# Slot positions of VectorE's work in a chunk, layer-norm application on ScalarE, and later tail steps on TensorE

**Profiler page.** The page is one execution under the profiler, slowest core; times in us unless marked ns, Lnnn a source line. Parts: engine busy times, 40 slices in busy tenths (PEclk is TensorE's granted clock), DMA queues, the critical chain, the costliest instruction groups (busy, mean ns, idle before and its releaser), DMA issues.

```text
span 1448.5 us, 25523 instructions
## 1 busy us (share of the span) xinstructions
PE 1256.0 (87%) x6928; PEld 714.8 (49%) x6929; DVE 1101.1 (76%) x2157; ACT 1035.3 (71%) x980; POOL 975.9 (67%) x949
## 2 busy tenths in 40 slices
PE   0998999789979997999799979997999859999970
PEld 0344444344434443444344434443444459999960
DVE  7879697969796978797788878886876555555549
ACT  0996889588959895988689778967898335555540
POOL 1677648774878477848784877587667158887870
PEclk9999999999999999999999999998999969999995
DMA  9635242523252334323432423242262113333339
GB/s 263 158 78 140 58 114 65 136 65 93 66 134 63 98 86 114 85 76 89 111 85 77 117 83 92 71 121 78 56 188 79 24 46 97 97 93 87 90 88 322
DMA packets 178978, 147.92 MB, mean 102 GB/s; under 512 B 85080, under 2 KB 157152, under 8 KB 178912
## 3 DMA queue, kind: packets, MB, share of 16 engines
q1 hardware_dynamic: 145376, 91.56, 23.7%
q0 software_dynamic: 25088, 51.50, 12.5%
q10 hardware_dynamic: 8448, 4.20, 1.0%
HBM read 97.80 MB, written 32.59 MB: 90 GB/s over the span
## 4 chain that ended last, share of the span: by engine, by line
PE 33%; DVE 27%; issue 24%; ACT 5%; SPq 4%; POOL 3%; DMA 2%; DVEq 1%; POOLq 0%; ACTq 0%
PE slot L1113 25%; PE slot L1211 4%; DVE agg L806 4%; DVE onehot L796 3%; ACT onehot L571 3%; DVE shared L712 2%; DVE shared L700 2%; POOL pair_rows L552 2%; ACT onehot L579 2%; DVE halves L742 1%; SPq L405 1%; DVE onehot L1091 1%; DVE found L717 1%; DVE onehot L1096 1%; SPq L409 1%
## 5 line engine op out<-in xcount | busy, mean ns | idle before, releaser
L1113 PE MATMUL slot<-onehot,xparts 128*128 128x512 f16 x4352 | 970.8, 384 | 49.5 <-DVE onehot L796 49.0
L500 POOL DMA_INDIRECT near<-feat,nb_row x512 | 628.2, 1227 | 315.2 <-issue 156.1
L1113 PEld LDWEIGHTS slot<-onehot,xparts 128*128 128x128 f16 x4352 | 429.3, 99 | 558.6 <-issue 73.7
L579 ACT ACTIVATE onehot<-onehot,one 128x2048 f16<-128x2048 f16 x224 | 434.7, 1988 | 0.0
L806 DVE TENSOR_TENSOR agg<-slot,agg 128x512 f32<-128x512 f32 x256 | 175.4, 685 | 154.6 <-PE slot L1113 153.2
L571 ACT ACTIVATE onehot<-shared,slot_bias 128x2048 f16<-128x2048 f16 x112 | 217.7, 1991 | 38.0 <-PE slot L1113 26.2
L571 ACT ACTIVATE onehot<-rank_t,slot_bias 128x2048 f16<-128x2048 f16 x112 | 217.6, 1990 | 26.3 <-PE slot L1113 26.1
L511 POOL DMA_INDIRECT dispatched<-pay,pos_i x128 | 164.4, 1284 | 78.2 <-DVEq L902 39.5
L552 POOL DMA_INDIRECT pair_rows<-onehot,pair_i x144 | 142.9, 992 | 35.9 <-POOL pair_i L543 23.9
L1211 PE MATMUL slot<-onehot,xs 128*128 128x128 f32 x1152 | 157.1, 280 | 2.6 <-DVE xs L1048 2.4
L707 DVE TENSOR_TENSOR_SCAN shared<-shared 128x1024 f16<-128x1024 f16 x64 | 146.6, 2291 | 2.2
(11 more groups left out here) (141 smaller groups left out, 947.2 us busy)
## 6 DMA issues: line engine op xcount, KB each, us to landing
adj_in<-in_adj SPq DMA_DIRECT2D x64, 512.0 KB, 4.0
onehot<-dispatched SPq DMA_DIRECT2D x144, 64.5 KB
near<-feat,nb_row POOLq DMA_INDIRECT x512, 3.0
shared<-pair_rows SPq DMA_DIRECT2D x16, 512.0 KB, 6.0
xin<-in_x SPq DMA_DIRECT2D x8, 512.0 KB, 3.9
feat<-fill SPq DMA_DIRECT2D x4, 1024.0 KB
feat<-xs SPq DMA_DIRECT2D x8, 512.0 KB, 3.2
shared<-in_L_ffn_w SPq DMA_DIRECT2D x2, 2048.0 KB, 12.7
```

What stands on the lines that cost most here:

```text
L500: pool.indirect_dma_start(out=near[:, i, c, :], out_offset=None, in_=feat[:, :], in_offset=bass.IndirectOffsetOnAxis(ap=nb_row[:, h, i, c: ...
L579: last = act.activation(part, part, ACT.Relu, bias=one[:, 0:1], scale=-1.0)
L1113: last = pe.matmul(bank[r][:, :], xparts[:, h, j, part_, :], onehot[:, r, j * CH:(j + 1) * CH], start=(j == 0 and part_ == 0), stop=(j == ...
```

**Old kernel.**

- time, median of 3 (range): 1450.34 us (1449.03 to 1451.09)
- profiled execution, own time / span: 1450.21 us / 1448.5 us
- TensorE busy: 1256.0 us (87%)
- VectorE busy: 1101.1 us (76%)
- ScalarE busy: 1035.3 us (71%)
- GpSimd busy: 975.9 us (67%)
- mean granted clock of TensorE: 0.96 of full
- stretch 60 to 1080 us: `agg` maximum, one (VectorE): 685 ns
- one compare for a one-hot (VectorE): 1,226 ns
- count scan over 1024 columns, one: 2,291 ns
- lookup (find index), one: 1,219 ns
- layer norm 1 applied to one tile (VectorE) / layer norm 2: 364 ns / 351 ns

**Task.**

```python
x = x + _L0_gnn_ref(adj, _layernorm(x), W, b)
x = x + _L0_ffn_ref(_layernorm(x), gate_w, gate_b, w1, w2, w3)

# _L0_gnn_ref: the first S = 25 neighbours of each node
scores = jnp.where(A != 0, -jnp.arange(N), -jnp.inf)
vals, idx = jax.lax.top_k(scores, S)
valid = vals > -jnp.inf
feats = jnp.where(valid[..., None], X[idx], -jnp.inf)   # gathered per graph
agg = feats.max(axis=2)
agg = jnp.where((degree <= S)[..., None], jnp.maximum(agg, 0.0), agg)
out = relu(concatenate([X, agg]) @ W + b)

# _L0_ffn_ref: top-2 of 16 experts
probs = softmax(x @ gate_w + gate_b)
expert_out = (silu(x @ w1[e]) * (x @ w2[e])) @ w3[e]
out = sum over the two best e of expert_out * normalised prob
```

**Patch.** The slot numbers at which VectorE, ScalarE and TensorE do the preparation and tail steps are new. On VectorE the compare for the one-hot three slots ahead now stands first in a slot, ahead of everything else. ScalarE makes the one-hots of 6 slots instead of 7, VectorE those of 11. ScalarE applies both layer norms, as scale times input plus bias, with VectorE computing the bias as minus mean times scale; both copies of a `pay` row are written by one ScalarE activation with a broadcast input, where VectorE wrote the first and ScalarE copied the second. GpSimd scatters the `pay` rows of a graph after two of the next chunk's gathers instead of three. TensorE's tail steps stand 1 to 5 slots later. The tail of the last chunk uses the same new functions.

```diff
     AHEAD = 3
-    ACT_SLOTS = (1, 3, 6, 8, 11, 13, 16)
+    ACT_SLOTS = (1, 4, 7, 10, 13, 16)
     assert 0 not in ACT_SLOTS
     ACT_N, DVE_N = len(ACT_SLOTS), S - len(ACT_SLOTS)
-    REDUCED = (3, 7, 11, 15)
-    MEMBER_AT, FIND_AT, ROWS_AT = (0, 2, 4, 6), (1, 3, 5, 7), 8
-    PAY_AT, LOGIT_AT = (5, 8), (8, 11)
+
+    COUNT_AT, FIND_AT, ROWS_AT = (0, 2, 5, 10), (1, 3, 7, 11), 12
+    REDUCED = (4, 9, 12, 15)
+    MERGE_AT, GNN_AT = 3, 6
+    ROOT2_AT, SCALE2_AT, PAY_AT, X2_AT, LOGIT_AT, LOGITS_AT = 7, (8, 10), (9, 12), (10, 13), (12, 15), (12, 16)
+    LN1_AT, ROOT1_AT, SCALE1_AT, XS_AT, HI_AT, LO_AT = 8, 9, 10, 11, 12, 14
+    ROUTE_AT, POSITIONS_AT = 13, 16
...
             def store_features(b):
-                sp.wait_ge(s_ln1, LN1 * (b + 1))
+                sp.wait_ge(s_xs, b + 1)
                 sp.dma_start(feat[ds(b * FEAT, N), :].rearrange("(t p) c -> p t c", p=P), xs[:, :, :])\
                     .then_inc(s_feat, 16)
...
                         gather(k, h, i)
-                    for i in range(CT - 1):
-                        gather(k + 1, 1, i)
+                    gather(k + 1, 1, 0)
+                    gather(k + 1, 1, 1)
                     if fin:
                         scatter(b - 1)
-                    gather(k + 1, 1, CT - 1)
+                    gather(k + 1, 1, 2)
                     if fin:
                         pool.wait_ge(s_scat, 16 * 2 * NB * b)
                         pool.sem_inc(s_sent, 1)
+                    gather(k + 1, 1, 3)
             assert n[0] == N_CONST
             pool.wait_ge(s_absent, 16 * (B * N // FILL + 1))
...
+            def apply1(k, b):
+
+                act.wait_ge(s_ln1, LN1 * (b + 1))
+                wait(act, s_xt, k - 1)
+                wait(act, s_parts, k)
+                wait(act, s_feat, 16 * b)
+                for t in range(NB):
+                    last = act.activation(xs[:, t, :], xin[:, t, :], ACT.Identity, bias=std1[:, 3, t:t + 1],
+                                          scale=std1[:, 2, t:t + 1])
+                last.then_inc(s_xs, 1)
+
             def hi_part(k, b):
-                act.wait_ge(s_ln1, LN1 * (b + 1))
+                act.wait_ge(s_xs, b + 1)
                 wait(act, s_slot, S * (k - 1))
                 act.activation(xparts[:, 0, :, 0, :], xs[:, :, :], ACT.Copy).then_inc(s_hi, 1)
...
-            def second_pay(k, h):
-                act.wait_ge(s_pay, k + 1)
-                act.activation(pay[:, 1, h, :, 0:C], pay[:, 0, h, :, 0:C], ACT.Copy).then_inc(s_pay2, 1)
+            def apply2(k, h):
+
+                act.wait_ge(s_ln2, LN2 * (k + 1))
+                act.wait_ge(s_col, k + 1)
+                for t in range(CT):
+                    last = act.activation(pay[:, :, h, t, 0:C], x1[:, CT * k + t, :].unsqueeze(1).broadcast_to([P, 2, C]),
+                                          ACT.Identity, bias=std2[:, 3, t:t + 1], scale=std2[:, 2, t:t + 1])
+                last.then_inc(s_pay, 1)
             def evac_x2(k):
...
                         evac_xs(k - 1)
+                    if fin and s == ROOT2_AT:
+                        root2(k - 1)
                     if fin and s == PAY_AT[h]:
-                        root2(k - 1)
-                    if fin and s == LOGIT_AT[h] - 1:
-                        second_pay(k - 1, 1 - h)
+                        apply2(k - 1, 1 - h)
+                    if fin and s == X2_AT[h]:
                         evac_x2(k - 1)
-                    if prep and h and s == 7:
+                    if prep and h and s == ROOT1_AT:
                         root1(b + 1)
-                    if prep and h and s == 9:
+                    if prep and h and s == XS_AT:
+                        apply1(k + 1, b + 1)
+                    if prep and h and s == HI_AT:
                         hi_part(k + 1, b + 1)
-                    if prep and not h and s == 9:
+                    if prep and not h and s == HI_AT:
                         second_chunk(k + 1)
                     for step, ahead in ((finish_onehot, s + AHEAD), (distances, s + AHEAD + 1)):
...
-            def ln1_apply(k, b):
+            def ln1_scale(b):
                 dve.wait_ge(s_std1, b + 1)
                 dve.reciprocal(std1[:, 2, :], std1[:, 1, :]).then_inc(s_ln1, 1)
                 dve.wait_ge(s_ln1, LN1 * b + LN1_VAR + 1)
-                wait(dve, s_xt, k - 1)
-                wait(dve, s_parts, k)
-                wait(dve, s_feat, 16 * b)
-                for t in range(NB):
-                    last = dve.tensor_scalar(xs[:, t, :], xin[:, t, :], mv1[:, t, 0:1], std1[:, 2, t:t + 1],
-                                             ALU.subtract, ALU.mult)
-                last.then_inc(s_ln1, 1)
+                dve.scalar_tensor_tensor(out=std1[:, 3, :], in0=mv1[:, :, 0], scalar=-1.0, in1=std1[:, 2, :],
+                                         op0=ALU.mult, op1=ALU.mult).then_inc(s_ln1, 1)
             def lo_part(b):
...
-            def ln2_apply(k, b, h):
+            def ln2_scale(k, b, h):
                 dve.wait_ge(s_std2, k + 1)
                 dve.reciprocal(std2[:, 2, :], std2[:, 1, :]).then_inc(s_ln2, 1)
                 dve.wait_ge(s_sent, b + 1)
-                dve.tensor_scalar(pay[:, :, h, :, C], pay[:, :, h, :, C], float(2 * N), None, ALU.add)
-                dve.wait_ge(s_ln2, LN2 * (k + 1))
-                for t in range(CT):
-                    last = dve.tensor_scalar(pay[:, 0, h, t, 0:C], x1[:, CT * k + t, :], mv2[:, t, 0:1],
-                                             std2[:, 2, t:t + 1], ALU.subtract, ALU.mult)
-                last.then_inc(s_pay, 1)
+                dve.tensor_scalar(pay[:, :, h, :, C], pay[:, :, h, :, C], float(2 * N), None, ALU.add).then_inc(s_col, 1)
+                dve.wait_ge(s_ln2, LN2 * k + LN2_VAR + 1)
+                dve.scalar_tensor_tensor(out=std2[:, 3, :], in0=mv2[:, :, 0], scalar=-1.0, in1=std2[:, 2, :],
+                                         op0=ALU.mult, op1=ALU.mult).then_inc(s_ln2, 1)
             def logits_out(k, h):
                 dve.wait_ge(s_lg, k + 1)
...
                 for s in range(S):
-                    if prep and s in MEMBER_AT:
-                        make_member(k + 1, MEMBER_AT.index(s))
-                        count_members(k + 1, MEMBER_AT.index(s))
+                    ahead = s + AHEAD
+                    if ahead < S:
+                        make_onehot(k, h, ahead)
+                    elif prep:
+                        make_onehot(k + 1, 1 - h, ahead - S)
+                    if fin and s == MERGE_AT:
+                        agg_merge(k - 1, 1 - h)
+                    if fin and s == GNN_AT:
+                        gnn_out(k - 1, fb, 1 - h)
+                        ln2_stats(k - 1)
+                    if fin and s == SCALE2_AT[h]:
+                        ln2_scale(k - 1, fb, 1 - h)
+                    if prep and h and s == LN1_AT:
+                        ln1_stats(k + 1, b + 1)
+                    if prep and h and s == SCALE1_AT:
+                        ln1_scale(b + 1)
+                    if prep and s in COUNT_AT:
+                        make_member(k + 1, COUNT_AT.index(s))
+                        count_members(k + 1, COUNT_AT.index(s))
                     if prep and s in FIND_AT:
                         rank_members(k + 1, FIND_AT.index(s))
                         find_members(k + 1, FIND_AT.index(s))
-                    if fin and s == 2:
-                        agg_merge(k - 1, 1 - h)
-                    if fin and s == 4:
-                        gnn_out(k - 1, fb, 1 - h)
                     if prep and s == ROWS_AT:
                         neighbour_rows(k + 1, 1 - h)
-                    if fin and s == PAY_AT[h] - 1:
-                        ln2_stats(k - 1)
-                    if fin and s == PAY_AT[h]:
-                        ln2_apply(k - 1, fb, 1 - h)
                     if s in REDUCED:
                         near_reduce(k, b, h, REDUCED.index(s))
-                    if prep and h and s == 6:
-                        ln1_stats(k + 1, b + 1)
-                    if prep and h and s == 8:
-                        ln1_apply(k + 1, b + 1)
-                    if fin and s == LOGIT_AT[h]:
+                    if fin and s == LOGITS_AT[h]:
                         logits_out(k - 1, 1 - h)
-                    if fin and h == 0 and s == 9:
+                    if fin and h == 0 and s == ROUTE_AT:
                         route_first(fb)
-                    if prep and h and s == 10:
+                    if prep and h and s == LO_AT:
                         lo_part(b + 1)
-                    if fin and h == 0 and s == 12:
+                    if fin and h == 0 and s == POSITIONS_AT:
                         route_second(fb)
                     if not prep and s == 6:
                         known_counts()
                     if not prep and s in (7, 8):
                         known_tiles(s - 7)
-                    ahead = s + AHEAD
```

(30 more changed lines are left out.)

**After the run.** Faster: a run takes 4.9% less time than it did.

The changed kernel takes 1378.77 us (1377.45 to 1380.01, four runs) against 1450.71 us before in the same session: a ratio of 0.951, 95% interval 0.9495 to 0.9524, or 72 us less.

The account below looks back on a forecast made before the run. TensorE was taken to bound the chunks, its time lying in gaps: 75.8 us of waits plus 12 us of slower clock, some 88 us. About 60 us was expected back, giving 1390 us, range 1362 to 1432.

Parts of the forecast that it names:

- The bound and the mechanism: TensorE in the chunks: four main waits add up to 75.8 us; spreading VectorE's work and later tail steps close most.
- About two slots behind its producer: TensorE's tail steps: each now stands about two slots behind its producer, so most waits for `pay`, x2 copy, transposed features close.
- eight or four: VectorE, each chunk: it gains one compare and loses eight or four norm tiles, which about balances.
- The size: Whole kernel: about 60 us of the 88 us in TensorE's gaps expected back.
- the slow clock behind the waits: TensorE's products behind a wait: one took 5.36 us against 3.62 us, 1.74 us for each of seven graphs, another 12 us.
- some 88 us at most: TensorE's gaps: the most that can be had from waits and slower clock, with the products themselves staying as they are.
- ScalarE's slack: ScalarE, each chunk: loses four activations of about 1.99 us, gains the smaller norm applications, so has more slack.
- this chain of VectorE, ScalarE, TensorE within three slots: Second chunk of a graph: the x2 path goes through these three engines within three slots, named as what stays; no size given.
- With the compare first: VectorE's slots: spread over 17 slots and with the compare first, its work no longer bunches; no separate size given.
- The gathers: GpSimd, four slots later, nearly sets the pace; slower side: TensorE stops 7 us in 15 chunks, 105 us, 1467 us; slower 0.11.

**Why the prediction was right on the time and not in every step.**

**The bound and the mechanism: right for the spread, open in part for the later tail.** The prediction said that TensorE bounds the chunks, that the time lies in its waits of 75.8 us and in slow products behind them, and that spreading VectorE's work while the tail steps move about two slots behind their producers would close most of it. The waits in the chunks fell by 55 us and TensorE's busy time in them by 17.0 us, and the two are the whole gain of 72 us, 1450.7 to 1378.8 us: the main cause is that TensorE's waits for its tail inputs and for one-hots closed. The spread is needed for it: with VectorE's counts, lookups and reductions put back in their old slots the kernel took 1469.4 us, and with both norms applied by VectorE the same step back cost 64 us, 1348.5 to 1412.1 us. Later tail steps alone are not enough: with the x2 transposes, logits and routing later in the otherwise old kernel, it took 1419.8 us, 29 us of the 72, since TensorE no longer waited for `pay` but met late one-hots instead, 31.8 us from VectorE and 10.0 us from ScalarE. For the other half the evidence is weaker. With tail steps of TensorE one or two slots earlier the changed kernel took 1468.3 us, but there the x2 transposes and the output product stood closer to their producers (no slot behind ScalarE's norm, one behind the merge) than in the kernel before (two slots each). The steps that got their old distance of one slot back, the transposes of the neighbour maxima and the logits, brought no wait back in the chunks. No run has the spread with the old tail slots, so how the 72 us divide between the two halves stays open. The one-hot split of 6 and 11 slots and the earlier scatter were not tried by themselves either.

**"About two slots behind its producer": wrong for the largest wait.** TensorE's steps moved by one to four slots (the five is VectorE's reading of the logits), but their producers moved too. The x2 transposes stood two slots behind VectorE's `pay` before and stand only one slot behind ScalarE's `pay` now, and that is the one step at which TensorE still waits, 22.4 us. The prediction also has VectorE lose "eight or four" norm tiles a chunk; it is twelve in a graph's second chunk and four in the first, and VectorE's busy time fell by 11 us (1101.1 to 1090.1) where the prediction had gain and loss about balance.

**The size: 72 us, forecast 60.** The term that was too small is the slow clock behind the waits. The prediction counted one product a graph at 5.36 instead of 3.62 us, 12 us in all. In the changed kernel the products became 9.3 us shorter (970.8 to 961.5) with 22 us of waits left. With both norms applied by VectorE, where nearly all waits in the chunks are gone, the products together took 15.9 us less than in the kernel before (954.9 us) and the transposes of `pay` 3.8 us less (14.0 to 10.2). The rest of the fall in busy time is mostly the ends of products, which overlap with the next step unless it waits: two products in a row take 7.07 us and not twice 3.62, so each end is worth 0.17 us. These ends were not in the sum at all. That run took 1348.5 us against 1449.0 us of the kernel before, 100 us less, so that "some 88 us at most" was too low a ceiling. That 1390 us still lay close to 1378.8 us is in part luck: the ceiling was too low, while two parts of the change that were counted as help cost 30 and 22 us, as told next. The clock of TensorE in the kernel before, in the stretch of the 3.62 us product and in that of the 5.36 us product behind a wait of 5.5 us (start and end, length and busy time, then the granted clock):

```profile
556.00:560.00 4.00, 3.32 (x16) 1.00 0.38 84
...
566.00:572.00 6.00, 6.00 (x20) 0.65 0.48 128
```

So TensorE ran at its 1.2 GHz level instead of 2.4 GHz for part of the second stretch. The Trainium skill, "TensorE: Matmul & The Clock Gate", Part 1, says that "the default state is throttled, and activity releases the throttle"; these two rows agree, with 0.65 of the clock behind the wait, though not every wait had this effect (see the last section).

**ScalarE's slack: wrong as an argument.** The prediction held that ScalarE, relieved of a slot of one-hots, had room for the norms. It has room on average (962.3 of 1376.1 us busy) but not at the moment that counts: in one graph `pay`'s bias was ready at 531.1 us and ScalarE, in order, first finished a one-hot and applied the other norm, so that `pay` was written 8.9 us after the bias began. The prediction did name this chain of VectorE, ScalarE, TensorE within three slots as what would stay; it stayed, 22.4 us of wait, and moving the norms back to VectorE removed it and 30 us. The activations themselves cost what the Trainium skill has in "ScalarE: Activation LUTs", section "What ACT_TABLE_LOAD costs": 186 ns and 0.833 ns a column, and about 93 ns more for each of scale and bias that is a per-partition operand, as both are here, which makes an estimate of 479 ns for 128 columns. The trace agrees: the activations of the first norm took 479 ns each in the mean (60 to 1000 us). They overlap, so that eight took 3.17 us, against 2.14 us for the eight tiles on VectorE.

**"With the compare first": wrong.** The prediction counted the compare's new place, first in VectorE's slot, as part of the cure. It cost 22 us: with the compare last in its slot and all else as changed, the kernel took 1356.7 us. The one-hots had enough lead once the work was spread, none came late, and a compare ahead of everything makes each of VectorE's tail steps in the slot wait for it, and for the buffer that it needs (14.7 us of idle time on VectorE). `pay` was written 1.9 us sooner with the compare last, in the chunk that was read.

**The gathers: no pace set.** The prediction feared that GpSimd, with gathers starting four slots later, would nearly set the pace, and made that the way to the slower side. VectorE waited for gathered rows 4.2 us between 60 and 1010 us, and no wait of TensorE in the chunks ends on them.

**What to carry to other kernels.**

Where several in-order engines walk the same slots, count for each step of a side chain how many slots lie between producer and consumer, and how far the producer's own program lags at that slot: later tail steps without the spread won 29 us here, and the rest of the wait moved from `pay` to one-hots. Before work is moved to the less busy engine, look at what stands ahead of it there in program order, since the four norm tiles that VectorE could do in 1.1 us waited 6.7 us here behind ScalarE's other work. After a change with several parts that gains, undo the parts one at a time: two of them here cost 22 and 30 us, each undone by itself. A part is undone only when the old distances come back; a step that lands closer than before tests something else. When busy time falls, read the instructions' own time before the clock is named, since instructions that no longer wait also overlap their ends.

**What the runs showed of the hardware.**

A wait of nearly the same length does not always bring the slow clock. Behind a wait of 3.47 us for `pay` the changed kernel's next two products took 7.07 us; behind one of 3.46 us, later in the same run, 9.39 us:

```profile
669.25 1.11 PE L1161 MATMUL fin_ps<-ident,pay 128*128 128x128 f32 x4 [3.46 <-ACT pay L629]
670.15 9.39 PE L1131 MATMUL slot<-onehot,xparts 128*128 128x512 f16 x32
```

The granted clock was 1.00 of full in the first case (540 to 548 us) and 0.76 in the second (670 to 680 us). With the tail steps moved earlier, a shorter wait of 2.97 us was followed by one product of 5.30 us where 3.62 us is usual, at a granted clock of 0.72 (494 to 500 us). So such a wait cost its products between nothing and 2.3 us (9.39 - 7.07) on top of itself; over all chunks the change made the products 9.3 us shorter beside 55 us less of waits, about a sixth.
